# One operation for three weighted products, and one score sum over four lanes in the slots of three chains

## The chip, the cores and the metric

One core of a Trainium2 chip runs the kernel. The metric is the device time of one execution in microseconds. TensorE (PE in the profile, its weight loads PEld), VectorE (DVE), ScalarE (ACT) and GpSimd (POOL) run their own instruction queues in order and wait for each other by semaphores; SyncE (SP) issues most of the transfers.

## What is computed

An adaptive-layernorm block on `x` of 4 sequences, 1024 tokens and 128 channels: an attention-like scan, a gated residual, and a mixture of eight experts of which each token uses two. The change lies in the scan. It combines each token with the one d tokens before it, d = 1, 2, 4 ... 512, with softmax weights between the 4 lanes (32 channels each) of the two:

```python
def _combine(left, right, W):
    q = left.reshape(B, T, LANES, hd)
    k = right.reshape(B, T, LANES, hd)
    v = ((left + right) @ W).reshape(B, T, LANES, hd)
    scores = jnp.einsum('btld,btmd->btlm', q, k) * hd ** (-0.5)
    att = jax.nn.softmax(scores, axis=-1)
    z = jnp.einsum('btlm,btmd->btld', att, v)
    denom = (1.0 + jnp.arange(LANES, dtype=z.dtype))[None, None, :, None]
    z = _rms_norm(z) / denom
    return left + z.reshape(B, T, C)

while d < T:
    ident = jnp.broadcast_to(identity.astype(x.dtype), (B, d, C))
    shifted = jnp.concatenate([ident, x[:, :-d]], axis=1)
    x = _combine(shifted, x, W)
    d *= 2
```

## The kernel before

The scan of one sequence is a chain of 10 stages (levels), and the 4 chains make 40 stages. `order` (lines 71 to 77) deals them out by hand: in the first 30 stages chains 0 and 1 and, by turns, 2 or 3 follow each other, so that a stage's predecessor lies three or more stages back; the last ten alternate between chains 2 and 3. `waits_for_neighbour(n)` is true where the stage two places back is the predecessor, as in stages 31 to 39; the code calls these late. A slot is here the time from one stage's weighted products to the next one's, numbered by the first of the two stages. It holds the end of stage n and the beginning of stage n+1.

A stage works on 128 partitions with 8 tokens each. Lane 0 serves as the reference: scores and values of lanes 1 to 3 are taken as differences to it (`KEYS` = 3), so each token has 4 x 3 scores and 4 x 3 weights.

- POOL: `differences` (line 629) writes `keys`, `products` (642) multiplies `left` by `keys`, one operation for each of the four lanes, and `finish` (651) adds z to `left` in two halves and so writes the new state, once DVE has written z. In position n its order is: lanes 0 and 1 of stage n+1, `finish(n - 1)`, lanes 2 and 3 of stage n+1, `differences(n + 2)`. In late stages all four lanes follow the finish and the differences.
- DVE: `sum_products` (1411) sums `prod` over the channels into `score`, lanes 0 and 1 first and then 2 and 3, each after POOL's products of these lanes. Then come `soften` (maximum 1429, subtraction 1431), `mean_square` (1417) and `root_argument` of the stage before, `weights_of_mix` (1456 to 1460), the inverse root and `scale` (1447, which writes z of the stage before), and `mix`: three products of weights and values (1471), one for each key lane, each announced to TensorE except the last, and an addition (1476). In late stages the mean square of the stage before stands between the two sums.
- TensorE: `add_terms` (1079) sums the three key lanes of `terms` into `ps_h` by matmuls with the identity, two halves for each lane, 12 matmul instructions in the profile. The first lane starts when its product is there, the last after DVE's addition. It stands behind the value matmuls of the stage (1090) and the transposes of the next one (1056 to 1065). Shifts below 8 tokens (levels 0 to 2) need two matmuls for each transposed block, others one.
- ScalarE: squares `ps_h` into `z_sq` (906), computes the exponential of the softmax (1004), an approximate inverse root (896 to 901), and copies the transposes out (839).

Beside the stages from position 28 on, work of the next parts (projection, residual, normalisation, expert choice, scattering of rows) is put between. The experts' steps follow, from some 680 us.

The semaphore `summed` counts score sums, two for each stage: DVE waits for it ahead of the maximum, POOL ahead of writing over the buffer of two stages ago, SyncE once ahead of the first load of the expert part. `terms_ready` counts the first two products of each stage for TensorE.

Of the kernel before, what the change touches and what calls it, by code (L numbers as in the profile page):

```python
# [26 lines left out]
ALU = mybir.AluOpType  # L27
# [3 lines left out]
P = 128  # L31
LANES = 4
# [6 lines left out]
def adaln_block(nc, x, W_up, W_v, W_proj, identity, W_scan_raw, gate_w, w1, w2, c, wmod, out):  # L39
    B, T, C = x.shape  # L40
    E, _, F = w1.shape
    J = T // P
    HD = C // LANES
    KEYS = LANES - 1
# [33 lines left out]
    STAGES = len(order)  # L78

    def before(n):  # L80
        b, level = order[n]
        return order.index((b, level - 1)) if level else -1

    def waits_for_neighbour(n):
        return before(n) == n - 2 and n >= 2
    SA, CA, GA, SB, CB, GB = range(6)

    with ExitStack() as ctx:
        def sb(name, shape, dt=F32):
            return ctx.enter_context(nc.sbuf_tensor(name, shape, dt))  # L90
# [4 lines left out]
        def sem(name):  # L95
            return ctx.enter_context(nc.semaphore(name))
# [43 lines left out]
        terms = sb("terms", [P, J, LANES, KEYS, HD])  # L140
# [8 lines left out]
        att = sb("att", [P, 2, J, LANES, KEYS])  # L149
# [109 lines left out]
        keys_ready, pool_prod, summed, terms_ready = (  # L259
            sem("keys_ready"), sem("pool_prod"), sem("summed"), sem("terms_ready"))  # L260
# [133 lines left out]
        for position in sorted(beside):  # L394
            items = beside.pop(position)
            for kind, *of in items:
                if kind == "steps":
                    n = min(of[0], BLOCKS + 2 - done)
# [4 lines left out]
        last = load_at  # L403
# [45 lines left out]
        def run_beside(n, does):  # L449

            for kind, *of in beside.get(n, ()):
                if kind in does:
                    does[kind](*of)
# [25 lines left out]
        def left_count(n):  # L479

            return 16 * sum(left_dmas(order[m][1]) for m in range(n % LEFTS, n + 1, LEFTS))

        def chunk_blocks(q):
            return min(CHUNK, BLOCKS - q % CHUNKS * CHUNK)

        def back_count(q):

            return 16 * sum(chunk_blocks(r) for r in range(q % BUFFERS, q + 1, BUFFERS))
# [9 lines left out]
        def _(sp):  # L498
# [9 lines left out]
            for pair in range(PAIRS):  # L508
                for a in range(0, BLOCKS, EMPTY_BLOCKS):
                    n = min(EMPTY_BLOCKS, BLOCKS - a)  # L510
# [16 lines left out]
            def load(q):  # L527

                pair, c = divmod(q, CHUNKS)
                if q >= BUFFERS:  # L530

                    sp.wait_ge(rows_back[q % BUFFERS], back_count(q - BUFFERS))
                if q == 0:
                    sp.wait_ge(summed, 2 * STAGES)
                if c == 0:
                    for b in (2 * pair, 2 * pair + 1):
                        sp.wait_ge(scattered[b], 16 * 2 * J)
                n = chunk_blocks(q)
                sp.dma_start(rows_sb[:, q % BUFFERS, 0:n], sorted_h[pair][c * CHUNK * P:(c * CHUNK + n) * P]
                             .rearrange("(k p) c -> p k c", p=P)).then_inc(rows_in[q % BUFFERS], 16)  # L540
# [17 lines left out]
            for n, (b, level) in enumerate(order):  # L558
                d = 1 << level
# [32 lines left out]
        def _(pool):  # L592
# [23 lines left out]
            tt = nc.gpsimd.tensor_tensor  # L616
# [15 lines left out]
            def products(n, lanes):  # L632

                if lanes[0] == 0:
                    pool.wait_ge(left_in[n % LEFTS], left_count(n))
                    pool.wait_ge(keys_ready, n + 1)
                    if n >= 2:

                        pool.wait_ge(summed, 2 * (n - 1))
                l4 = left[:, n % LEFTS].rearrange("p j (l d) -> p j l d", l=LANES)  # L640
                for l in lanes:
                    tt(prod[:, n % 2, :, l], l4[:, :, l:l + 1, :].to_broadcast([P, J, KEYS, HD]), keys[:],  # L642
                       ALU.mult).then_inc(pool_prod, 1)
# [143 lines left out]

            differences(0)
            products(0, range(LANES))
            modulate_early(3, 8)  # L790
            differences(1)
# [236 lines left out]
        def _(pe):  # L1028
# [40 lines left out]
            def add_terms(n):  # L1069

                if n >= 1:
                    pe.wait_ge(own_scaled, n)
                for m in range(KEYS):
                    if m < KEYS - 1:
                        pe.wait_ge(terms_ready, (KEYS - 1) * n + m + 1)
                    else:
                        pe.wait_ge(v_free, v_use[order[n]] + 1)
                    for half in range(2):
                        last = nc.tensor.matmul(ps_h[:, half], eye[:], terms[:, half * J // 2:(half + 1) * J // 2, :, m],  # L1079
                                                start=(m == 0), stop=(m == KEYS - 1))  # L1080
                        if m == KEYS - 1:
                            last.then_inc(z_full, 1)
# [182 lines left out]
        def _(dve):  # L1265
            count = [0]

            def step(ins):

                ins.then_inc(dve_done, 1)  # L1270
                count[0] += 1
                return count[0]

            def after(n):
                dve.wait_ge(dve_done, n)

            tt, ts, stt = nc.vector.tensor_tensor, nc.vector.tensor_scalar, nc.vector.scalar_tensor_tensor
            nc.vector.memset(ones[:], 1.0).then_inc(dve_const, 1)
            for l in range(LANES):
                last = nc.vector.memset(lane_sq[:, :, l:l + 1], float((l + 1) ** 2))  # L1280
# [127 lines left out]
            def sum_products(n, lanes):  # L1408

                dve.wait_ge(pool_prod, LANES * n + lanes.stop)  # L1410
                nc.vector.tensor_reduce(score[:, n % 2, :, lanes, 1:], prod[:, n % 2, :, lanes], AX,  # L1411
                                        ALU.add).then_inc(summed, 1)

            def mean_square(n):

                dve.wait_ge(zsq_ready, 2 * n + 2)
                return step(nc.vector.tensor_reduce(ms, z_sq[:].rearrange("p j (l d) -> p j l d", l=LANES), AX, ALU.add))  # L1417

            def root_argument(n, k):

                after(k)
                stt(out=arg[:, n % 2], in0=ms, scalar=1e-8, in1=lane_sq[:], op0=ALU.add,
                    op1=ALU.mult).then_inc(arg_ready, 1)

            def soften(n):

                s = n % 2
                dve.wait_ge(summed, 2 * n + 2)
                k = step(nc.vector.tensor_reduce(high, score[:, s], AX, ALU.max))
                after(k)  # L1430
                tt(shifted[:, s], score[:, s], high.rearrange("p j (l m) -> p j l m", m=1)
                   .to_broadcast([P, J, LANES, LANES]), ALU.subtract).then_inc(shifted_ready, 1)
# [30 lines left out]
            def mix(n, k):  # L1463

                b, level = order[n]
                s = n % 2
                after(k)
                dve.wait_ge(v_full, v_use[b, level] + 1)
                v4 = ps_v[:].rearrange("p (j m d) -> p j m d", m=LANES, d=HD)
                for m in range(KEYS):  # L1470
                    last = tt(terms[:, :, :, m], att[:, s, :, :, m:m + 1].to_broadcast([P, J, LANES, HD]),  # L1471
                              v4[:, :, 1 + m:2 + m].to_broadcast([P, J, LANES, HD]), ALU.mult)
                    if m < KEYS - 1:
                        last.then_inc(terms_ready, 1)
                after(step(last))
                tt(terms[:, :, :, 2], terms[:, :, :, 2], v4[:, :, 0:1].to_broadcast([P, J, LANES, HD]),
                   ALU.add).then_inc(v_free, 1)

# [144 lines left out]
            for n in range(positions):  # L1623
                late = n < STAGES and waits_for_neighbour(n)
                if n < STAGES:
                    sum_products(n, slice(0, 2))
                    if not late:
                        sum_products(n, slice(2, LANES))
                        soften(n)
                if 1 <= n <= STAGES:  # L1630
                    k = mean_square(n - 1)
                    root_argument(n - 1, k)
                if late:
                    sum_products(n, slice(2, LANES))
                elif n < STAGES:
                    k = weights_of_mix(n)
                if 1 <= n <= STAGES:
                    inverse_of_root(n - 1)
                    scale(n - 1)
                if late:  # L1640
                    soften(n)
                    k = weights_of_mix(n)
                if n < STAGES:
                    mix(n, k)
                run_beside(n, {"residual": residual, "qv_own": qv, "shift_own": shift, "variance": lambda b: variance(B + b, b),
                               "modulate": lambda b: modulate(B + b, b, CB, None), "choose": choose,
                               "weigh": weigh, "place": place_rows, "final": final, "gate_rows": gate_rows,
                               "finish_own": finish_own, "variance_own": variance_own})
# [27 lines left out]
```

## Time and profile before

| | |
|---|---|
| median of 3 runs | 889.78 us (888.16 to 890.82) |
| profiled execution | 891.69 us |
| its span, first to last instruction | 889.9 us |
| mean granted TensorE clock | 0.888 of full speed |
| busy PE, DVE, ACT, POOL | 696.4, 629.1, 269.2, 670.3 us |

A row of the profile names the engine, the line of the kernel, the operation, what it writes and reads by the program's names, the shapes and a count. In a timeline the first number is the start in us from the span's start, the second the time from the first start to the last end of the merged instructions; a bracket gives how long the engine stood idle before and what ended that. Successive DVE operations overlap a little at their ends.

### The profile page before, as it was taken

The numbers are of one execution on the slowest core, as the hardware profiler recorded it, in microseconds if no ns is written. First come the engines' busy times: TensorE is split into PE (matmuls) and PEld (weight loads), VectorE is DVE, ScalarE is ACT, GpSimd is POOL, SyncE is SP. The second block draws the span as 40 slices with busy tenths as digits, with TensorE's granted clock in tenths as the row PEclk, the third lists the DMA queues.
The fourth block names the chain that finished last, engine by engine and source line by source line (L and its number), as shares of the span: only waits on it lengthen the run. The fifth ranks groups of instructions, "written<-read, shape, count | busy, mean of one in ns | idle before, by whom it ended". The sixth has DMA issues, their size and how long they took to land. (4 is left out here: it accounts for less than half of the span.)

```text
span 889.9 us, 12022 instructions
## 1 busy us (share of the span) xinstructions
PE 696.4 (78%) x3910; PEld 522.9 (59%) x3910; DVE 629.1 (71%) x875; ACT 269.2 (30%) x666; POOL 670.3 (75%) x500
## 2 busy tenths in 40 slices
PE   5769999888988888889875466756673699999981
PEld 3558766646646554555454344533332699989981
DVE  6657899999999999999999997897652740000033
ACT  3332322222222222222222122111111456656640
POOL 6897799998898898889886466468885617777761
PEclk9889999989999989999898787687886889999996
DMA  9910011110111011111101000011114237777774
GB/s 270 182 51 25 37 35 48 48 47 28 45 48 47 26 48 47 41 31 48 48 1 40 8 24 25 23 33 45 51 36 115 73 98 217 203 227 228 222 266 153
DMA packets 56515, 73.14 MB, mean 82 GB/s; under 512 B 7156, under 2 KB 32804, under 8 KB 56456
## 3 DMA queue, kind: packets, MB, share of 16 engines
q1 hardware_dynamic: 50728, 62.76, 25.7%
q0 software_dynamic: 4544, 9.38, 3.0%
q8 instruction: 34, 0.56, 0.3%
q10 hardware_dynamic: 1184, 0.24, 0.1%
q14 instruction: 25, 0.20, 0.1%
HBM read 34.72 MB, written 16.66 MB: 58 GB/s over the span
## 5 line engine op out<-in xcount | busy, mean ns | idle before, releaser
L1079 PE MATMUL ps_h<-terms,eye 128*128 128x512 f32 x480 | 255.7, 690 | 114.4 <-DVE terms L1471 114.4
L642 POOL TENSOR_TENSOR prod<-left,keys 128x768 f32<-128x768 f32 x160 | 288.3, 1827 | 18.3 <-DMA left<-ident_row 14.3
L1079 PEld LDWEIGHTS ps_h<-terms,eye 128*128 128x128 f32 x480 | 101.7, 222 | 241.6 <-issue 231.2
L651 POOL TENSOR_TENSOR q_sb<-left,z 128x512 f32<-128x512 f32 x78 | 97.2, 1268 | 79.3 <-DVE z L1447 79.2
L1411 DVE TENSOR_REDUCE score<-prod 128x48 f32<-128x1536 f32 x80 | 137.1, 1744 | 21.2 <-POOL prod L642 21.2
L1471 DVE TENSOR_TENSOR terms<-att,ps_v 128x1024 f32<-128x1024 f32 x120 | 138.9, 1212 | 0.4
L906 ACT ACTIVATE z_sq<-ps_h 128x512 f32<-128x512 f32 x80 | 47.8, 597 | 278.5 <-PE ps_h L1079 278.5
L703 POOL DMA_INDIRECT back_y<-prod,back_row x78 | 77.0, 988 | 41.6 <-ACT prod L989 23.1
L1617 DVE TENSOR_TENSOR v_sb<-v_sb,q_sb 128x1024 f32<-128x1024 f32 x4 | 4.9, 1222 | 136.6 <-DMA q_sb<-back_y 136.6
L1205 PE MATMUL ps_h<-rows_t,w_now 128*128 128x128 f32 x624 | 85.6, 282 | 4.4 <-DMA w_now<-in_L_ffn_w_dram 4.4
L1090 PEld LDWEIGHTS ps_v<-w_scan,both_t 128*128 128x128 f32 x640 | 78.4, 195 | 16.0 <-issue 14.1
L1216 PE MATMUL ps_y<-w_sb,hid_t 128*128 x624 | 84.4, 279 | 2.4 <-ACT prod L989 2.4
L1205 PEld LDWEIGHTS ps_h<-rows_t,w_now 128*128 128x128 f32 x624 | 78.9, 198 | 4.9 <-DMA w_now<-in_L_ffn_w_dram 4.9
L1090 PE MATMUL ps_v<-w_scan,both_t 128*128 128x128 f32 x640 | 80.6, 280 | 1.2 <-ACT h_t L930 1.2
L1216 PEld LDWEIGHTS ps_y<-w_sb,hid_t 128*128 128x128 f32 x624 | 77.5, 195 | 3.0 <-issue 3.0
L690 POOL DMA_INDIRECT sorted_h<-h,row x64 | 64.1, 1002 | 19.3 <-issue 16.0
L629 POOL TENSOR_TENSOR keys<-q_sb 128x768 f32<-128x768 f32 x40 | 72.6, 1815 | 4.9
L1056 PE MATMUL ps_t<-eye_and,q_sb 128*128 128x128 f32 x448 | 63.8, 287 | 0.0
L839 ACT ACTIVATE both_t<-ps_t 128x512 f32<-128x512 f32 x80 | 47.0, 594 | 50.6 <-PE ps_t L1065 34.4
L1417 DVE TENSOR_REDUCE ps_y<-z_sq 128x32 f32<-128x1024 f32 x40 | 48.9, 1222 | 15.8 <-ACT z_sq L906 15.8
L1056 PEld LDWEIGHTS ps_t<-eye_and,q_sb 128*128 128x128 f32 x448 | 56.4, 196 | 5.0 <-issue 3.7
L983 ACT ACTIVATE hid_t<-ps_h 128x512 f32<-128x512 f32 x78 | 46.6, 597 | 39.9 <-PE ps_h L1205 39.3
(214 smaller groups left out, 928.7 us busy)
## 6 DMA issues: line engine op xcount, KB each, us to landing
w_now<-in_L_ffn_w_dram SPq DMA_DIRECT2D x78, 256.0 KB
left<-q_sb SPq DMA_DIRECT2D x36, 224.0 KB
prod<-sorted_h SPq DMA_DIRECT2D x18, 260.0 KB, 3.8
sorted_h<-terms SPq DMA_DIRECT2D x2, 1300.0 KB, 21.6
sorted_h<-terms SPq DMA_DIRECT2D x2, 1235.0 KB, 20.0
x_sb<-in_L_attn_x_dram SPq DMA_DIRECT2D x4, 512.0 KB, 6.7
v_sb<-back_y SPq DMA_DIRECT2D x4, 512.0 KB, 4.4
q_sb<-back_y SPq DMA_DIRECT2D x4, 512.0 KB, 5.3
```

The source lines that it names most:

```text
L629: tt(keys[:], q4[:, :, 1:LANES, :], q4[:, :, 0:1, :].to_broadcast([P, J, KEYS, HD]), ALU.subtract).then_inc(keys_ready, 1)
L642: tt(prod[:, n % 2, :, l], l4[:, :, l:l + 1, :].to_broadcast([P, J, KEYS, HD]), keys[:], ALU.mult).then_inc(pool_prod, 1)
L651: tt(q_sb[:, b, at], left[:, n % LEFTS, at], z[:, n % 2, at], ALU.add).then_inc(ready, 1)
L690: nc.gpsimd.indirect_dma_start(out=sorted_h[pair], out_offset=bass.IndirectOffsetOnAxis(ap=row[:, pair, k, i:i + 1], axis=0), in_=h2[:, i, ...
L703: nc.gpsimd.indirect_dma_start(out=back_y[pair], out_offset=bass.IndirectOffsetOnAxis(ap=back_row[:, buf, k:k + 1], axis=0), in_=rows_sb[: ...
L1056: last = nc.tensor.matmul(into, q_sb[:, b, j], eye_and[:, level - 3], start=j == slots[0], stop=False)
L1079: last = nc.tensor.matmul(ps_h[:, half], eye[:], terms[:, half * J // 2:(half + 1) * J // 2, :, m], start=(m == 0), stop=(m == KEYS - 1))
L1090: last = nc.tensor.matmul(ps_v[:, j * width:(j + 1) * width], src_t[:, j * P:(j + 1) * P], rhs, start=True, stop=True)
L1205: last = nc.tensor.matmul(ps_h[:, h % 2, f * P:(f + 1) * P], w1_now[:, h % WEIGHT_BUFFERS, f * P:(f + 1) * P], rows_t[:, h % 2], start=Tru ...
L1216: last = nc.tensor.matmul(ps_y[:, 1, 0:C], hid_t[:, y % 2, f], w2_sb[:, bass.ds(e, 1), f, :].rearrange("p a c -> p (a c)"), start=(f == 0) ...
L1411: nc.vector.tensor_reduce(score[:, n % 2, :, lanes, 1:], prod[:, n % 2, :, lanes], AX, ALU.add).then_inc(summed, 1)
L1471: last = tt(terms[:, :, :, m], att[:, s, :, :, m:m + 1].to_broadcast([P, J, LANES, HD]), v4[:, :, 1 + m:2 + m].to_broadcast([P, J, LANES, ...
```

## The change

Three things. `mix` writes all three key lanes of `terms` with one operation on 128 x 3072 elements and announces that once; the addition after it waits for it, and TensorE's first two lanes both wait for that announcement. In stages 0 to 30 `sum_products` runs once over all four lanes, after POOL's product of lane 3; the late stages keep two sums. `sums_until(n)` counts the sums up to stage n, and the three waits on `summed` use it.

```diff
+    def sums_until(n):
+        return sum(2 if waits_for_neighbour(m) else 1 for m in range(n + 1))
...
                 if q == 0:
-                    sp.wait_ge(summed, 2 * STAGES)
+                    sp.wait_ge(summed, sums_until(STAGES - 1))
...
                     if n >= 2:
-                        pool.wait_ge(summed, 2 * (n - 1))
+                        pool.wait_ge(summed, sums_until(n - 2))
...
                     if m < KEYS - 1:
-                        pe.wait_ge(terms_ready, (KEYS - 1) * n + m + 1)
+                        pe.wait_ge(terms_ready, n + 1)
...
             def soften(n):
                 s = n % 2
-                dve.wait_ge(summed, 2 * n + 2)
+                dve.wait_ge(summed, sums_until(n))
...
-                for m in range(KEYS):
-                    last = tt(terms[:, :, :, m], att[:, s, :, :, m:m + 1].to_broadcast([P, J, LANES, HD]),
-                              v4[:, :, 1 + m:2 + m].to_broadcast([P, J, LANES, HD]), ALU.mult)
-                    if m < KEYS - 1:
-                        last.then_inc(terms_ready, 1)
-                after(step(last))
+                last = tt(terms[:], att[:, s].rearrange("p j l (m d) -> p j l m d", d=1)
+                          .to_broadcast([P, J, LANES, KEYS, HD]),
+                          v4[:, :, 1:].rearrange("p j (l m) d -> p j l m d", l=1).to_broadcast([P, J, LANES, KEYS, HD]),
+                          ALU.mult)
+                last.then_inc(terms_ready, 1)
+                dve.wait_ge(terms_ready, n + 1)
...
                 if n < STAGES:
-                    sum_products(n, slice(0, 2))
+                    sum_products(n, slice(0, 2) if late else slice(0, LANES))
                     if not late:
-                        sum_products(n, slice(2, LANES))
                         soften(n)
```

## Rows read from the trace of the kernel before

**Rows 1.** The page: busy tenths in 40 slices of the span, and TensorE's granted clock.

```profile
DVE  6657899999999999999999997897652740000033
...
POOL 6897799998898898889886466468885617777761
PEclk9889999989999989999898787687886889999996
```

**Rows 2.** The page: costliest groups, busy us, mean ns of one, idle before and releaser.

```profile
L1079 PE MATMUL ps_h<-terms,eye 128*128 128x512 f32 x480 | 255.7, 690 | 114.4 <-DVE terms L1471 114.4
...
L1411 DVE TENSOR_REDUCE score<-prod 128x48 f32<-128x1536 f32 x80 | 137.1, 1744 | 21.2 <-POOL prod L642 21.2
L1471 DVE TENSOR_TENSOR terms<-att,ps_v 128x1024 f32<-128x1024 f32 x120 | 138.9, 1212 | 0.4
```

**Rows 3.** Timeline, slot 18, at full TensorE clock.

```profile
309.32 3.47 DVE L1471 TENSOR_TENSOR terms<-att,ps_v 128x1024 f32<-128x1024 f32 x3
309.48 2.49 POOL L651 TENSOR_TENSOR q_sb<-left,z 128x512 f32<-128x512 f32 x2 [1.27 <-DVE z L1447]
...
310.68 5.41 PE L1079 MATMUL ps_h<-terms,eye 128*128 128x512 f32 x12 [1.43 <-DVE terms L1471]
...
311.93 3.58 POOL L642 TENSOR_TENSOR prod<-left,keys 128x768 f32<-128x768 f32 x2
...
313.96 3.40 DVE L1411 TENSOR_REDUCE score<-prod 128x48 f32<-128x1536 f32 x2
...
316.12 0.60 ACT L906 ACTIVATE z_sq<-ps_h 128x512 f32<-128x512 f32 x1 [0.26 <-PE ps_h L1079]
...
317.94 1.22 DVE L1417 TENSOR_REDUCE ps_y<-z_sq 128x32 f32<-128x1024 f32 x1
...
320.63 1.22 DVE L1447 TENSOR_TENSOR z<-ps_h,root 128x1024 f32<-128x1024 f32 x1
```

**Rows 4.** Timeline, slot 19, the one that follows.

```profile
321.77 3.47 DVE L1471 TENSOR_TENSOR terms<-att,ps_v 128x1024 f32<-128x1024 f32 x3
...
323.13 8.32 PE L1079 MATMUL ps_h<-terms,eye 128*128 128x512 f32 x12 [2.65 <-DVE terms L1471]
...
331.49 0.60 ACT L906 ACTIVATE z_sq<-ps_h 128x512 f32<-128x512 f32 x1 [0.26 <-PE ps_h L1079]
...
332.11 1.23 DVE L1417 TENSOR_REDUCE ps_y<-z_sq 128x32 f32<-128x1024 f32 x1 [1.65 <-ACT z_sq L906]
```

**Rows 5.** Busy time in two us of slot 19; behind POOL the granted clock.

```profile
324.00:326.00 2.00, 2.00 (x4) 0.85 (x3) 1.97 (x3) 0.00 (x0) 2.00 (x2) 0.50 0.55 166
```

**Rows 6.** Timeline, DVE: first and last of ten waits for the squares.

```profile
190.25 1.23 DVE L1417 TENSOR_REDUCE ps_y<-z_sq 128x32 f32<-128x1024 f32 x1 [0.17 <-ACT z_sq L906]
...
434.56 1.23 DVE L1417 TENSOR_REDUCE ps_y<-z_sq 128x32 f32<-128x1024 f32 x1 [1.60 <-ACT z_sq L906]
```

**Rows 7.** Timeline, slot 0.

```profile
74.65 3.48 DVE L1471 TENSOR_TENSOR terms<-att,ps_v 128x1024 f32<-128x1024 f32 x3
...
81.19 5.32 PE L1079 MATMUL ps_h<-terms,eye 128*128 128x512 f32 x12
...
87.17 1.23 DVE L1417 TENSOR_REDUCE ps_y<-z_sq 128x32 f32<-128x1024 f32 x1 [3.82 <-ACT z_sq L906]
```

**Rows 8.** Timeline, DVE: end of slot 1, products of stages 2 and 30, mean square of 30.

```profile
104.21 0.29 DVE L1456 TENSOR_REDUCE total<-expo 128x32 f32<-128x128 f32 x1 [3.12 <-ACT expo L1004]
...
106.69 3.47 DVE L1471 TENSOR_TENSOR terms<-att,ps_v 128x1024 f32<-128x1024 f32 x3
...
464.52 3.47 DVE L1471 TENSOR_TENSOR terms<-att,ps_v 128x1024 f32<-128x1024 f32 x3
...
480.11 1.21 DVE L1417 TENSOR_REDUCE ps_y<-z_sq 128x32 f32<-128x1024 f32 x1
```

**Rows 9.** Timeline: second sum in slot 29, mean square of slot 33, squares of slot 36.

```profile
458.37 1.75 DVE L1411 TENSOR_REDUCE score<-prod 128x48 f32<-128x1536 f32 x1 [1.13 <-POOL prod L642]
...
547.67 1.23 DVE L1417 TENSOR_REDUCE ps_y<-z_sq 128x32 f32<-128x1024 f32 x1 [0.71 <-ACT z_sq L906]
...
611.88 0.60 ACT L906 ACTIVATE z_sq<-ps_h 128x512 f32<-128x512 f32 x1 [0.26 <-PE ps_h L1079]
```

## The prediction

> **What bounds the kernel now.** The page's busy time by slices comes first [rows 1]. From slice 6 to 21 VectorE (DVE) shows 9 and GpSimd (POOL) 8 or 9. That is the stretch of slots 2 to 29, in which three chains of the scan take turns; it is 358 of the 890 us. The engine to shorten seems to be DVE. The groups by line say otherwise [rows 2]: TensorE stood idle 114.4 us ahead of the matmuls that add the terms, nearly all for DVE's weighted products, and the score sums already waited 21.2 us for POOL. So I read one slot in order of time [rows 3]. Follow the lag of each engine behind the others:
>
> - DVE: products from 309.32 (three operations in 3.47 us), one more addition, two score sums from 313.96 to 317.36, mean square at 317.94, scaling of z at 320.63 to 321.85, next products at 321.77. A slot is 12.45 us.
> - POOL: it starts finishing the state at 309.48, as soon as z of the slot before is written, and the products of lanes 2 and 3 run from 311.93 to 315.51. The second score sum reads these. It starts some 1.7 us after the first, at about 315.6, so POOL is just in time: the split of the sum hides 1.7 us of POOL's work.
> - TensorE: the burst of 12 matmuls starts at 310.68, 0.15 us after the first of the three products, and ScalarE's squares end at 316.72, 1.22 us before DVE wants them.
>
> Three engines thus close one loop, with about 0 us of slack on POOL and 1.2 us on TensorE. The next slot [rows 4] shows what happens if TensorE loses that slack: after 2.65 us without work its clock is granted at 0.50 for a while [rows 5], the burst takes 8.32 us and DVE waits 1.65 us. In ten of the 27 slots from 2 to 28 DVE so waits, from 0.17 to 1.65 us, 7.1 us in all [rows 4, 6].
>
> **The change part by part.**
>
> *One product operation, not three.* No row shows 3072 elements. The sum over 1536 takes 1.744 us [rows 2], the mean square over 1024 takes 1.22 [rows 3]: 1.02 ns per element. So 1.212 + 2048 x 1.02 ns = 3.30 us is taken (an estimate); the ends are 3.13 (3072 x 1.02 ns, nothing fixed) and 3.64 (3 x 1.212). Against 3.47 DVE saves 0.17 us per slot. But the first two matmul groups, which could start after 1.21 us, now wait for the whole: the burst starts 3.45 us after the products' start (3.30 + the 0.15 seen now), not 1.36. It is 2.1 us later in all 40 stages. What TensorE gains is that nothing interrupts the burst: in slot 0, where it ran without a break, it took 5.32 us and the squares were done by 87.15, 5.96 us after its start [rows 7]. So at full clock the squares end 3.45 + 5.96 = 9.41 us after the products' start, now 7.40: 2.0 us later.
>
> *One score sum, not two, in stages 0 to 30.* One operation of 3072 elements is 1.744 + 1536 x 1.02 ns = 3.31 us (same kind of ends, 3.13 and 3.49), against 3.40 for two. It now starts when POOL has done lanes 2 and 3. Behind this wait, on DVE's queue, lie the maximum, the mean square of the stage before, the root and z; and POOL's next step (finish) waits for that z. The loop in rows 3: finish starts 309.48, lanes 2 and 3 end 315.51, sum from 315.6 to 318.9; from the end of the sum to the end of z it is 321.85 - 317.36 = 4.49 us, so z ends at 323.4 and finish starts at 323.5. The slot becomes 14.0 us, 1.55 more. No new work explains it, only the 1.7 us that the split hid. POOL's wait for the buffer of two stages ago counts the same sums in another unit and costs nothing: POOL reaches it last of all.
>
> *TensorE in the new slot.* The loop over TensorE: 9.41 to the squares, 0.02 to the mean square (mean square at 87.17), 2.69 to z, 1.14 to the next products: 13.26 us at full clock, below 14.0, so hidden. Each loss d by the low clock is added: the slot is the larger of 14.0 and 13.26 + d, and TensorE decides from d = 0.74. What d will be I take from the ten slots: squares that came with a wait w were late by w + 1.22, so d was 1.4 to 2.9, mean 1.9. And when the low clock comes: in eight of the 27 slots TensorE idled 2.45 to 2.66 us before the burst, and in seven the clock fell; of the 19 with a shorter idle (1.43 in rows 3) it fell in three. In the new slot the idle is 13.26 - 5.3 (burst) - 4.4 (the rest: 12.45 - 2.65 - 5.4) = 3.6 us in the 18 slots whose next transposes are the short ones, and some 2.1 to 2.9 in the nine with the long ones (shifts below 8 tokens, 1.5 us more TensorE work). I take d = 2.0 for the 18 and 1.5 for the nine (about three in four, as the rows of 2.0 to 2.66 us bear out): 15.25 and 14.75 us.
>
> The Trainium skill (Perfetto Trace Analysis, Optimizing Scalar/DVE Operations) has both halves of this choice: grouping into larger operations can help when the engine is saturated, and where VectorE is not, but causes bubbles on other engines, breaking instructions up lets work finish sooner. By the first half the 9s of DVE would give 0.17 + 0.09 us back per slot, rival 3 below; the 114.4 us of idle TensorE stand for the second, by which the sum stays as it is here.
>
> *Sum.* Slots 2 to 29 take 464.52 - 106.69 = 357.8 us now [rows 8]. After: 18 x 15.25 + 9 x 14.75 + 15.3 = 422.6 us, where 15.3 is slot 29: there POOL also multiplies the finished chain, DVE already waited 1.13 us between its two sums [rows 9], and the whole sum starts only at that point (13.67 + 1.6). That is +64.7 us. The others:
> - Slot 0: the burst waits for TensorE's own work, started 6.5 us after the products [rows 7] (81.19 against 74.65); 0.
> - Slot 1: DVE waits 3.12 us for an exponential that stands on ScalarE behind what TensorE does after the burst [rows 8]: the full 2.1.
> - Slots 30 to 39, nine of them with two sums as before: where DVE has side work the squares lie ready for long (the mean square of stage 30 starts at 480.11 [rows 8], 15.6 us after its products) and the change gives back 0.17 us, four or five times: -0.7. Where DVE waited 0.71 us for the squares at 547.67 [rows 9] the full +2.1. In slot 36 the squares end at 612.48 [rows 9], 0.6 before their reader and 1.3 more before POOL's last products bind again; +1.3 with the clock low as it already is there. In 37 to 39 POOL sets the pace and a scatter queue the end: 0.
> - The expert stage, from 680 us on, is only moved.
>
> In all 64.7 + 2.1 - 0.7 + 2.1 + 1.3 = +69.5 us. The profiled execution took 891.69 us (span 889.9), 1.9 above the median of 889.78; put on its own time this gives 961.2, on the median 959.3. Forecast: 960 us.
>
> **The rivals.**
> 1. *POOL alone.* If the clock stays up (d below 0.74 everywhere), slots 2 to 28 are 14.0: 27 x 14.0 + 15.3 - 357.8 = +35.5, with the rest +4.8: 930 us. For it speaks that the burst is compact and one slot of eight with 2.45 us of idle kept its clock; against it the longer idle.
> 2. *The clock falls in every slot and stays low for the whole burst* as in the worst of rows 4 (w = 1.65, d = 2.9), or the product operation costs 3.64: 27 x 16.15 + 15.3 - 357.8 = +93.6, +5: 988 us. The idle between bursts speaks for it, the mean of 1.9 against.
> 3. *Faster.* DVE at 9 tenths is what counts, and the saved fixed parts are all that is felt: 28 slots x 0.26 + 9 x 0.17 = 9 us, 881 us. This needs lanes 2 and 3 done 1.7 us sooner than now; it decides in favour if POOL's products shorten from 1.79 us each to below 0.95 once DVE leaves it alone. In rows 3 nothing points there: POOL takes 3.58 us for two whatever DVE does.
> 4. *Nothing.* The sum's delay is real but z leaves the loop elsewhere, so that it cancels against the 0.26: 890 us. The loop in rows 3 has no such exit.
>
> **How the numbers follow.** Forecast 0.65, rival 1 0.14, rival 2 0.14, rival 3 0.04, rival 4 0.03. Slower by over 0.3%: 0.65 + 0.14 + 0.14 = 0.93; within 0.3% (2.7 us, about what a measurement of this kernel can tell from no change) 0.03; faster 0.04. The range goes from 935, a little above rival 1, to 988, rival 2: d between 0.9 and 2.9 in most slots, and the ends of the two operations' prices (0.3 us in 28 slots are 9 us) lie inside. Outside are rivals 1, 3 and 4 with some 0.2.
>
> **What would show it.** The products' line should have 40 operations of 3.3 us and the sums 31 of 3.3 beside 18 of 1.74. In slots 2 to 28 the score sum should carry a wait for POOL's products of 1.6 to 1.7 us where the squares are not later, the mean square a wait for the squares of 0.5 us or more in most, POOL idle before finish by 2 to 4 us, and the granted clock of the stretch should fall from mostly 9 tenths to 7 or 8. If the sum waits but the mean square does not, rival 1 holds; if the sum starts at once, the loop over POOL is misread; if slots 30 to 39 grow by much more than 5 us, the covers named there are not covers.

## The result and the profile after

| | before | after |
|---|---|---|
| median | 890.30 us (888.16 to 891.15, 4 runs) | 962.49 us (958.78 to 964.36, 4 runs) |
| ratio | | 1.081 (95% interval 1.0772 to 1.0847) |
| span of the profiled execution | 889.9 us | 960.5 us |
| mean granted TensorE clock | 0.888 | 0.854 |

The change costs 72 us. The forecast was 960, with a range from 935 to 988.

The page after, first the busy tenths of three engines, which answer to [rows 1], then the costliest groups, which answer to [rows 2]:

```profile
DVE  6667788877787778787788899699655543000033
...
POOL 7796777877778676877768564556888445777761
PEclk9789999978797978788787976787787779999986
...
L1082 PE MATMUL ps_h<-terms,eye 128*128 128x512 f32 x480 | 285.2, 757 | 165.7 <-DVE terms L1473 165.7
...
L654 POOL TENSOR_TENSOR q_sb<-left,z 128x512 f32<-128x512 f32 x78 | 97.0, 1265 | 149.4 <-DVE z L1450 149.3
...
L1473 DVE TENSOR_TENSOR terms<-att,ps_v 128x3072 f32<-128x3072 f32 x40 | 133.8, 3346 | 0.4
...
L1420 DVE TENSOR_REDUCE ps_y<-z_sq 128x32 f32<-128x1024 f32 x40 | 49.0, 1225 | 50.1 <-ACT z_sq L909 50.1
```

DVE has fallen from 9 tenths to 7 or 8, POOL from 8 or 9 to 6 to 8: no engine has more operations to do, all wait more. DVE's products take 133.8 us instead of 138.9. In return TensorE stands idle for them 165.7 us instead of 114.4, its matmuls that add the terms take 757 ns each instead of 690, and POOL's finish waits 149.4 us, nearly all for z (79.3 before).

The score sums of after, in the groups by line with shapes kept apart:

```profile
L1414 DVE TENSOR_REDUCE score<-prod 128x96 f32<-128x3072 f32 x31 | 103.9, 3353 | 46.2 <-POOL prod L645 46.2
...
L1414 DVE TENSOR_REDUCE score<-prod 128x48 f32<-128x1536 f32 x18 | 31.4, 1746 | 16.6 <-POOL prod L645 16.6
```

The 31 large sums wait 46.2 us for POOL, 1.49 us each; two of 1536 elements waited next to nothing in [rows 3].

Slot 5 of after, in the timeline, a slot in which TensorE's burst ran at full clock (compare [rows 3]):

```profile
151.80 3.34 DVE L1473 TENSOR_TENSOR terms<-att,ps_v 128x3072 f32<-128x3072 f32 x1
151.96 2.49 POOL L654 TENSOR_TENSOR q_sb<-left,z 128x512 f32<-128x512 f32 x2 [3.43 <-DVE z L1450]
154.41 3.56 POOL L645 TENSOR_TENSOR prod<-left,keys 128x768 f32<-128x768 f32 x2
...
155.28 5.39 PE L1082 MATMUL ps_h<-terms,eye 128*128 128x512 f32 x12 [2.14 <-DVE terms L1473]
...
158.00 3.35 DVE L1414 TENSOR_REDUCE score<-prod 128x96 f32<-128x3072 f32 x1 [1.60 <-POOL prod L645]
...
161.92 1.22 DVE L1420 TENSOR_REDUCE ps_y<-z_sq 128x32 f32<-128x1024 f32 x1
...
165.75 3.34 DVE L1473 TENSOR_TENSOR terms<-att,ps_v 128x3072 f32<-128x3072 f32 x1
```

The burst starts 3.48 us after the products' start, not 1.36. Here that costs nothing, since the mean square does not wait. What sets the slot is the loop over POOL: finish from 151.96, lanes 2 and 3 to 157.97, the sum at 158.00 after a wait of 1.60. The slot is 165.75 - 151.80 = 13.95 us, where it was 12.45. The busy time of each engine in slot 18 of before, and then in slot 5 of after (the slot's length, then PE, PEld, DVE):

```profile
309.32:321.77 12.45, 9.80 (x48) 6.50 (x48) 12.18 (x18) 3.69 (x9) 11.40 (x7) 1.00 0.14 43
```

```profile
151.80:165.75 13.95, 11.81 (x70) 8.64 (x69) 12.07 (x14) 3.42 (x9) 11.40 (x7) 1.00 0.11 39
```

Before, DVE worked 12.18 of 12.45 us: its own work filled the slot. After, it has 0.11 us less to do, and the slot is 1.5 us longer.

Slot 17 of after (compare [rows 4]), first in the timeline and then in its busy time by two us with the granted clock (the number after POOL's, 0.50 in the first row):

```profile
333.86 3.34 DVE L1473 TENSOR_TENSOR terms<-att,ps_v 128x3072 f32<-128x3072 f32 x1
...
337.35 8.05 PE L1082 MATMUL ps_h<-terms,eye 128*128 128x512 f32 x12 [3.57 <-DVE terms L1473]
...
340.04 3.35 DVE L1414 TENSOR_REDUCE score<-prod 128x96 f32<-128x3072 f32 x1 [1.58 <-POOL prod L645]
...
346.07 1.23 DVE L1420 TENSOR_REDUCE ps_y<-z_sq 128x32 f32<-128x1024 f32 x1 [2.02 <-ACT z_sq L909]
...
349.91 3.34 DVE L1473 TENSOR_TENSOR terms<-att,ps_v 128x3072 f32<-128x3072 f32 x1
```

```profile
338.00:340.00 2.00, 2.00 (x3) 0.67 (x2) 0.46 (x1) 0.00 (x0) 2.00 (x2) 0.50 0.47 136
340.00:342.00 2.00, 2.00 (x4) 0.91 (x3) 1.96 (x1) 0.00 (x0) 1.82 (x2) 0.50 0.00 0
342.00:344.00 2.00, 2.00 (x5) 0.76 (x5) 1.93 (x3) 0.00 (x0) 1.91 (x2) 0.82 0.00 0
```

TensorE idled 3.57 us, the clock is granted at 0.50 (1.2 of 2.4 GHz) until some time after 342, and the burst takes 8.05 us, not 5.39. The sum still waits 1.58 us for POOL, but then DVE waits 2.02 us more for the squares: the slot is 16.05 us. In 22 of the 27 slots from 2 to 28 the mean square waits so, from 0.74 to 2.39 us.

Where the 70.6 us between the two profiled executions lie (times between the starts of the products):

| stretch | before | after | change | forecast |
|---|---|---|---|---|
| slots 0 and 1 | 32.04 | 34.15 | +2.1 | +2.1 |
| slots 2 to 28 (27) | 344.16 | 409.65 | +65.5 | +63.1 |
| slot 29 | 13.67 | 16.12 | +2.5 | +1.6 |
| slots 30 to 38 | 194.80 | 194.53 | -0.3 | +2.7 |
| the rest | | | +0.8 | 0 |

### The profile page after: what moved, and what is told of

Same layout as the page of the kernel before. It is cut to its first block and busy times, and to the rows that moved or that the text cites. A ratio compares the mean times of both kernels' runs of the same rounds, so it can differ in the third digit from the quotient of the medians.

```text
span 960.5 us, 11911 instructions
## 1 busy us (share of the span) xinstructions
PE 724.0 (75%) x3910; PEld 534.1 (56%) x3910; DVE 626.9 (65%) x764; ACT 269.5 (28%) x666; POOL 668.7 (70%) x500
## 5 line engine op out<-in xcount | busy, mean ns | idle before, releaser
L1082 PE MATMUL ps_h<-terms,eye 128*128 128x512 f32 x480 | 285.2, 757 | 165.7 <-DVE terms L1473 165.7
L1082 PEld LDWEIGHTS ps_h<-terms,eye 128*128 128x128 f32 x480 | 114.3, 247 | 310.0 <-issue 310.0
L654 POOL TENSOR_TENSOR q_sb<-left,z 128x512 f32<-128x512 f32 x78 | 97.0, 1265 | 149.4 <-DVE z L1450 149.3
L1414 DVE TENSOR_REDUCE score<-prod 128x96 f32<-128x3072 f32 (+1 forms) x49 | 135.4, 2763 | 62.8 <-POOL prod L645 62.8
L1473 DVE TENSOR_TENSOR terms<-att,ps_v 128x3072 f32<-128x3072 f32 x40 | 133.8, 3346 | 0.4
```

The costliest lines, as they stand in the source:

```text
L654: tt(q_sb[:, b, at], left[:, n % LEFTS, at], z[:, n % 2, at], ALU.add).then_inc(ready, 1)
L1473: last = tt(terms[:], att[:, s].rearrange("p j l (m d) -> p j l m d", d=1) .to_broadcast([P, J, LANES, KEYS, HD]), v4[:, :, 1:].rearrange( ...
```

## The experiments

Theory: two loops, over POOL (the sum) and over TensorE (the products, longer where its clock falls); a slot lasts as long as the longer, and no less than DVE's own work, 12.45 us before. Rivals: one part alone makes the loss; or the clock makes none of it and DVE only waits for the order of the work.

Each ratio is to the kernel before as it was measured beside that kernel.

| kernel | median us | ratio to before (95% interval) | mean slot, 2 to 28 |
|---|---|---|---|
| the kernel before | 890.30 | | 12.75 us |
| the change | 962.49 | 1.081 (1.0772 to 1.0847) | 15.17 us |
| sums merged alone | 925.27 | 1.0406 (1.0364 to 1.0447) | 13.99 us |
| products merged alone | 950.39 | 1.0672 (1.0624 to 1.0720) | 14.89 us |
| the change, TensorE kept busy | 927.51 | 1.0435 (1.0379 to 1.0491) | 13.98 us |
| before, TensorE kept busy | 881.92 | 0.9899 (0.9854 to 0.9943) | 12.45 us |
| products merged, TensorE kept busy | 917.62 | 1.0286 (1.0226 to 1.0346) | 13.58 us |
| sums merged, three lanes ahead | 889.18 | 0.9984 (0.9962 to 1.0007) | 12.71 us |
| the change, three lanes ahead, busy | 918.69 | 1.0316 (1.0269 to 1.0363) | 13.58 us |
| sums merged, products 1 + 2, three lanes ahead, busy | 881.37 | 0.9883 (0.9841 to 0.9925) | 12.40 us |

**The sums alone.** The kernel before, with one score sum in stages 0 to 30:

```diff
-                    sum_products(n, slice(0, 2))
+                    sum_products(n, slice(0, 2) if late else slice(0, LANES))
                     if not late:
-                        sum_products(n, slice(2, LANES))
                         soften(n)
```

> Only the score sums are merged in stages 0 to 30; the three weighted products stay three operations, so the burst on TensorE starts 1.36 us after the first product as before. Theory (two loops): the slot follows the loop over POOL, 14.0 us in slots 2 to 28, and the squares have some 2.8 us of slack, so the low clock is hidden: 27 x 14.0 + 15.3 - 357.8 = +35 us, slots 30 to 39 unchanged: 925 us. Rival (the late burst alone makes the loss, the wait for POOL is covered): 890 us. Rival (the wait for POOL makes all of the loss): 962 us.

Measured: 925.27 us, slots of 13.99. A slot of it in the timeline:

```profile
315.56 3.47 DVE L1474 TENSOR_TENSOR terms<-att,ps_v 128x1024 f32<-128x1024 f32 x3
...
316.92 6.93 PE L1082 MATMUL ps_h<-terms,eye 128*128 128x512 f32 x12 [4.14 <-DVE terms L1474]
...
321.77 3.35 DVE L1414 TENSOR_REDUCE score<-prod 128x96 f32<-128x3072 f32 x1 [1.48 <-POOL prod L645]
...
325.70 1.22 DVE L1420 TENSOR_REDUCE ps_y<-z_sq 128x32 f32<-128x1024 f32 x1
...
329.53 3.47 DVE L1474 TENSOR_TENSOR terms<-att,ps_v 128x1024 f32<-128x1024 f32 x3
```

The wait for POOL is there, and the low clock too (the burst takes 6.93 us), but the mean square finds its squares ready, here and in 25 of the 27 slots (in the other two it waits 0.14 us at most): with three products the longer slot gives TensorE the time that the clock takes. So the sum costs its 1.5 us per slot by POOL alone.

**The products alone.** The kernel before, with the product operation of the change:

```diff
-                for m in range(KEYS):
-                    last = tt(terms[:, :, :, m], ...
+                last = tt(terms[:], ...
```

> Only the three products are merged; two score sums as before. Theory: the loop over TensorE alone sets the slot, 13.35 us plus the loss d by the low clock, with idle ahead of the burst of 2 to 3.6 us as in the changed kernel; d about 2.0 after the short transposes, 1.5 after the long: mean slot about 15.1, +62 us in slots 2 to 28, +4 elsewhere: 956 us, within 8 us of the changed kernel, though half of the change is undone. The score sum shows no wait for POOL. Rival (the wait for POOL is the main cause, the burst is hidden): 890 to 900 us.

Measured: 950.39 us. A slot at full clock, in the timeline:

```profile
312.13 3.34 DVE L1470 TENSOR_TENSOR terms<-att,ps_v 128x3072 f32<-128x3072 f32 x1
...
316.64 3.45 DVE L1411 TENSOR_REDUCE score<-prod 128x48 f32<-128x1536 f32 x2
...
321.67 1.23 DVE L1417 TENSOR_REDUCE ps_y<-z_sq 128x32 f32<-128x1024 f32 x1 [0.93 <-ACT z_sq L906]
...
325.52 3.35 DVE L1470 TENSOR_TENSOR terms<-att,ps_v 128x3072 f32<-128x3072 f32 x1
```

Neither sum waits; the mean square does, and the slot is 13.39 us. That is the loop over TensorE by itself, where the prediction had 13.26. The mean of 14.89 is what the clock adds. Alone the parts cost 4.1 and 6.7%, together 8.1%: the losses do not add up, since each hides behind the other.

**The change with TensorE kept busy.** The one thing added is work whose result nobody reads: matmuls into `ps_t` ahead of the transposes that write over it, in stages 3 to 30, four ahead of the short transposes and two ahead of the long ones.

```diff
+                if 3 <= n <= 30:
+                    pe.wait_ge(experts_in, 16)
+                    for k in range(2 if level < 3 else 4):
+                        nc.tensor.matmul(ps_t[:, k % 2 * 512:(k % 2 + 1) * 512], eye[:],
+                                         w2_sb[:, 0].rearrange("p k c -> p (k c)"), start=True, stop=True)
```

> The changed kernel with matmuls of no use into the transposes' PSUM area, ahead of the transposes of stages 3 to 30: four of 128x512 before the short transposes, two before the long, so that TensorE is idle for 1 us and not 2 to 4 us before the burst. They add work and write nothing that is read. Theory: the granted clock of the stretch stays at full, squares are in time, slots 2 to 28 are 14.0 us: 930 us, 32 us faster with more work. Rival (the low clock does not matter, or TensorE's work is what counts): 962 us or more.

Measured: 927.51 us. Its granted clock in the page, the group of the useless matmuls, and one slot in the timeline:

```profile
PEclk9889999999999999999999767787886879999996
...
L1050 PE MATMUL ps_t<-w_sb,eye 128*128 128x512 f32 x188 | 85.3, 593 | 0.0
```

```profile
321.79 5.39 PE L1087 MATMUL ps_h<-terms,eye 128*128 128x512 f32 x12 [0.72 <-DVE terms L1478]
...
324.51 3.35 DVE L1419 TENSOR_REDUCE score<-prod 128x96 f32<-128x3072 f32 x1 [1.62 <-POOL prod L645]
...
328.44 1.22 DVE L1425 TENSOR_REDUCE ps_y<-z_sq 128x32 f32<-128x1024 f32 x1
```

TensorE has 85.3 us more to do and the kernel is 35 us shorter. All 27 slots take 13.97 to 14.00 us, the burst 5.39, and only the wait for POOL is left. This is rival 1's slot. The low clock thus costs the changed kernel 962.49 - 927.51 = 35 us; part of that the kernel before pays too, as the next run shows.

**Before with TensorE kept busy.** The same matmuls in the kernel before, two ahead of the short transposes and none ahead of the long ones.

> The kernel before with two such matmuls ahead of the short transposes of stages 3 to 30, none ahead of the long, so that TensorE idles 0.9 us and not 2.65 us before the burst. Theory: the ten waits of the mean square for the squares, 7.1 us in all, go away: 883 us. Rival (TensorE's extra work delays the burst or the transposes): 890 us or more.

Measured: 881.92 us, ratio 0.9899: a gain of only 1%, but the whole interval (0.9854 to 0.9943) lies below 1. All slots from 2 to 28 are 12.44 to 12.46 us, no mean square waits in them any more; [rows 4] and [rows 6] show three of the ten that there were, 7.1 us in all. The useless matmuls take 7 to 8 us off the kernel before (888.93 beside it, 890.30 above) and 35 off the changed one. So some 27 of the change's 72 us are clock that the change lost, and some 45 (927.51 - 881.92) remain when TensorE is kept busy in both.

**Products merged, TensorE kept busy** (three useless matmuls and one), the kernel of the second experiment otherwise.

> Only the three products merged (two sums as before), with useless matmuls ahead of the transposes of stages 3 to 30: three before the short ones, one before the long, to keep the clock. Theory: the loop over TensorE without the low clock remains, 13.4 us a slot as the undisturbed slots of the run with merged products show: 27 x 13.4 + 14.4 - 357.8 = +18 us, +2 in slot 1: 909 us. That splits the 61 us of merged products alone into 20 for the later burst and 41 for the clock that falls behind it. Rival (the low clock is not caused by the idle): 950 us.

Measured: 917.62 us, 9 more than expected. Most slots are 13.39; in three the clock fell all the same. One of them in the timeline:

```profile
232.20 7.08 PE L1084 MATMUL ps_h<-terms,eye 128*128 128x512 f32 x12 [1.03 <-DVE terms L1475]
...
239.95 1.23 DVE L1422 TENSOR_REDUCE ps_y<-z_sq 128x32 f32<-128x1024 f32 x1 [2.64 <-ACT z_sq L906]
```

Here 1.03 us without work went ahead of the low clock; in the next slot the burst took 5.39 us after the same 1.03. The three falls (slots 11, 17 and 23) explain 3 x 1.7 = 5 us of the 9; the rest was not traced. With the clock up in nearly all slots, 2.9% of the products' 6.7% are left, and 4.0% against the kernel before with TensorE kept busy (881.92): the late start costs by itself, too.

**The sums merged, with POOL in another order.** If the sum waits only since two of its lanes come after finish, then three lanes ahead of finish must hide the wait.

```diff
-                    products(n + 1, range(0, 2))
+                    products(n + 1, range(0, 3))
...
-                        products(n + 1, range(2, LANES))
+                        products(n + 1, range(3, LANES))
```

> Only the score sums merged, and POOL's order changed: lanes 0 to 2 of the next stage ahead of the finish, lane 3 behind it (before: two and two). The products stay three. Theory: lane 3 ends some 4.4 us after z, before DVE reaches the sum (4.6), so the one sum costs no wait and the loop over POOL is 1.8 us shorter: a slot of 12.4 us, as before or a little less: 887 us, 38 us less than with the same sum and two lanes behind the finish. Rival (one sum of four lanes costs because it is one operation, wherever POOL's lanes stand): 925 us. Rival (POOL's three lanes ahead of the finish delay the finish): 890 to 900 us.

Measured: 889.18 us, ratio 0.9984: the loss of 4.1% is gone, with the same large sum. A slot in the timeline:

```profile
309.11 5.41 PE L1082 MATMUL ps_h<-terms,eye 128*128 128x512 f32 x12 [1.44 <-DVE terms L1474]
310.37 1.81 POOL L645 TENSOR_TENSOR prod<-left,keys 128x768 f32<-128x768 f32 x1
...
312.40 3.35 DVE L1414 TENSOR_REDUCE score<-prod 128x96 f32<-128x3072 f32 x1
```

Lane 3 is done at 312.18, and the sum starts as soon as DVE is free, as in all slots from 2 to 28 but one (slot 4, a wait of 0.71 us). Undisturbed slots are 12.40 us, 0.05 below those of before: that is all that a merged sum saves. The mean of 12.71 lies above, mostly since the clock falls here as it did before the change.

**The whole change, three lanes ahead, TensorE kept busy** (three useless matmuls and one).

> The whole change with POOL's order three and one, and the useless matmuls (three before the short transposes, one before the long). Theory: both the wait for POOL and the low clock are gone and only the later burst remains: slots of 13.35 us, 908 us, as with merged products and useless matmuls alone, and 20 us less than the change with useless matmuls. Rival (the wait for POOL is only partly the order's): 928 us.

Measured: 918.69 us, 11 more than expected, and 8.8 below the change with TensorE kept busy in the old order (there with four and two). No sum waits (31 sums with 0.2 us of idle in all), and undisturbed slots are 13.39 us: with POOL's loop out of the way the loop over TensorE decides, as in the products alone. Three falls of the clock cost 5 us again, and one in slot 29 another 1.7.

**The sums merged, the products in 1 + 2, three lanes ahead, TensorE kept busy** (two useless matmuls and none). The first product stays an operation of its own, so that TensorE can start; the other two become one.

```diff
+                step_1 = tt(terms[:, :, :, 0], att[:, s, :, :, 0:1] ...
+                step_1.then_inc(terms_ready, 1)
+                last = tt(terms[:, :, :, 1:], att[:, s, :, :, 1:] ...
+                last.then_inc(terms_ready, 1)
```

> A version made from what the runs show: one score sum with POOL's order three and one, the first weighted product alone and the other two in one operation (the burst starts 1.36 us after the first product as before), and two useless matmuls before the short transposes. Theory: neither POOL nor TensorE sets the slot and DVE's own work does, 12.45 - 0.06 - 0.08 = 12.3 us: 27 x 12.3 + 13.4 - 357.8 = -12 us: 877 us, 5 less than the kernel before with useless matmuls. Rival (the second and third product arrive too late for the burst): 885 us or more.

Measured: 881.37 us, ratio 0.9883. A slot in the timeline:

```profile
318.08 1.21 DVE L1478 TENSOR_TENSOR terms<-att,ps_v 128x1024 f32<-128x1024 f32 x1
319.20 2.28 DVE L1481 TENSOR_TENSOR terms<-att,ps_v 128x2048 f32<-128x2048 f32 x1
319.43 1.96 PE L1087 MATMUL ps_h<-terms,eye 128*128 128x512 f32 x4 [0.43 <-DVE terms L1478]
...
322.66 3.34 DVE L1419 TENSOR_REDUCE score<-prod 128x96 f32<-128x3072 f32 x1
```

TensorE starts 1.35 us after the products' start as before the change. Undisturbed slots are 12.33 us, the shortest of all, 0.12 below before. Over 27 slots that is 3 us, and two slots take 2 of them back (13.60 us in slot 4, where the sum waits 1.19 us for POOL, and 12.96 in slot 5, where the clock falls); so the kernel cannot be told from the kernel before with TensorE kept busy. These two beat both the kernel before and the change, by some 1% against before, and the first of them shows that TensorE's clock alone gives that 1%.

## Why the prediction was right, and where it was off

**The forecast's mechanism holds.** The slot is the longer of two loops: 14.0 us forecast for POOL's, 13.95 to 14.00 measured in slots at full clock and in nearly all of the change with TensorE kept busy; 13.26 for TensorE's, 13.39 in the undisturbed slots of the three kernels with merged products whose sums don't wait; start of the burst 3.45 forecast, 3.49 measured; squares at 9.41 and 9.51. Rival 1 (930) became true as soon as the clock was held up, at 927.51; rival 2 (988) is the price of 16.15 us in every slot, which was reached only in single ones (up to 16.43).

**Prices of the operations.** 3.30 and 3.31 us forecast, 3.346 and 3.353 measured, inside their bounds. Merging three products saves 3.47 - 3.34 = 0.13 us, not 0.17. Rival 3 would have needed these savings to be felt; POOL's products kept their 1.82 us (1.827 before).

**The clock, mis-sized in both groups.** For the 18 slots with short transposes 15.25 us was forecast and 15.55 came; from slot 19 to 28 they alternate, 14.79 to 14.80 and 15.92 to 15.96. For the nine with long ones 14.75 was forecast and 14.42 came: the clock fell in four of the nine, not in three of four. Nor did three of four follow from the rows that the prediction named for it: of the nine slots of before with 2.0 to 2.66 us of idle the clock had fallen in eight. The two errors, 18 x 0.30 - 9 x 0.33 = +2.4 us, mostly cancel, and that was luck: the total of slots 2 to 28 looks better than its terms were.

**Slot 29, wrong bound.** I let POOL set it, at 15.3, and took over the wait of 1.13 us in [rows 9]. It came out at 16.12, set by TensorE. In the timeline, POOL's finish in slot 29 of before, and then of after with the two waits of DVE that follow:

```profile
452.32 2.50 POOL L651 TENSOR_TENSOR q_sb<-left,z 128x512 f32<-128x512 f32 x2
```

```profile
518.59 2.48 POOL L654 TENSOR_TENSOR q_sb<-left,z 128x512 f32<-128x512 f32 x2 [1.00 <-DVE z L1450]
...
524.61 3.35 DVE L1414 TENSOR_REDUCE score<-prod 128x96 f32<-128x3072 f32 x1 [1.58 <-POOL prod L645]
...
530.52 1.23 DVE L1420 TENSOR_REDUCE ps_y<-z_sq 128x32 f32<-128x1024 f32 x1 [1.90 <-ACT z_sq L909]
```

Before, POOL's extra multiplication (2.36 us, in slot 28) had no idle time to go into, and finish came without a break, 1.47 us after the products' start at 450.85. After, the longer slots leave POOL idle time that takes it in: finish is on time, 0.16 us after the products at 518.43. With TensorE kept busy slot 29 of the change took 13.97 us, no more than the others. The step that failed is that I carried a wait of the old slot into a slot whose slack the change had altered.

**Slot 34, a gain I did not see.** Slot 33 grew by 1.9 and slot 36 by 1.7 (2.1 and 1.3 forecast). But slot 34 shrank from 24.27 to 21.49 and slot 37 from 19.54 to 18.56; I had put 0.17 and 0. TensorE in slot 34 of before, and then of after, in the timeline:

```profile
568.69 0.79 PE L1177 MATMUL ps_v<-chosen,upper 128*128 128x128 f32 x2 [4.80 <-DVE chosen L1546]
...
569.71 1.91 PE L1056 MATMUL ps_t<-eye_and,q_sb 128*128 128x128 f32 x8
```

```profile
640.58 0.49 PE L1180 MATMUL ps_v<-chosen,upper 128*128 128x128 f32 x2 [1.65 <-DVE chosen L1549]
...
641.13 1.06 PE L1059 MATMUL ps_t<-eye_and,q_sb 128*128 128x128 f32 x8
```

The later burst ends nearer to the work that follows it: 1.65 us without work instead of 4.80, and the next matmuls run at full clock. This is no accident of one execution: slot 34 takes 21.49 to 21.52 us in all five profiled kernels with the products in one operation and 24.25 to 24.29 in the four with the first one apart and no such later burst (before, the sums alone, three lanes ahead, 1 + 2); 22.96 in before with TensorE kept busy. Why slot 37 gains was not followed.

**VectorE was full, and merging lost all the same.** The prediction let the groups by line speak against DVE as the engine to shorten. But in slot 18 DVE worked 12.18 of 12.45 us, and the two kernels that gave DVE 0.06 and 0.12 us less to do (12.12 and 12.06 us in a slot), without a late start for anyone, had undisturbed slots of 12.40 and 12.33 us. The small saving was real; it was lost because each merged operation made another engine's loop longer than DVE's own work. The runs show TensorE's idle time ahead of the additions up by 51.3 us (114.4 to 165.7) where DVE's products lost 5.1 us of work. The Trainium skill (Perfetto Trace Analysis, Optimizing Scalar/DVE Operations) says that breaking instructions up may let work finish sooner where a VectorE that is not saturated causes bubbles on other engines. The trace agrees for the changed kernel, where DVE works 12.07 of 13.95 us in slot 5 and the kernel with the operations broken up is 72 us faster; for the kernel before, the 9 tenths in the busy line did mean a full engine.

**Expectations that missed.** The two kernels with merged products and busy TensorE came out 9 and 11 us above what I wrote, of which the clock's falls in the slots explain 5 and 7; the last kernel came out 4 us above, of which the two slots that took savings back explain 2.

## What to carry to other kernels

Before merging operations, ask who reads the first part early: the products fed TensorE 2.1 us sooner, and the split sum hid 1.7 us of POOL's work, while merging saves 0.05 to 0.13 us of VectorE's time. Such a saving counts only while nobody else's loop becomes the longest, even where the engine is full. Compute each engine's loop through a steady slot; the time is that of the longest, and losses on two loops do not add up. An engine that is pushed to start late has a second price if its clock drops in the gap, which here was some 27 of the 72 us.

## What the runs showed of the hardware

Work that nobody needs can shorten a kernel: 85.3 us of matmuls took 35 us off the changed kernel, and the kernel before became 1% faster. The length of the idle time alone does not tell whether the clock falls: in slot 3 of after the burst kept 5.39 us after 2.73 us of idle, in slot 4 it took 7.08 us after 2.71 (the slot is 15.09 us), and in a slot of the products with TensorE kept busy the clock fell after 1.03. What else decides was not isolated. In steady slots the falls settle into a pattern of two lengths, 14.80 and 15.93 us by turns, in the change and in the products alone.
